# Scores and query products of an attention kernel, taken in turns by TensorE

## The chip, the core and the metric

The kernel runs on one core of one Trainium2 chip. The metric is the device time of one execution in microseconds. The kernel before takes 651.09 us (median of 3 runs, 650.96 to 652.28). A core has five engines with in-order queues that meet only at semaphores: TensorE (PE; its weight loads are listed as PEld), VectorE (DVE), ScalarE (ACT), GpSimd (POOL) and SyncE (SP), which issues most DMAs. TensorE writes its results into PSUM, eight banks of 128 x 512 fp32 values.

## The reference, cut to what matters

```python
# x: 8 x 128 x 512, context: 8 x 128 x 512; 32 query heads in 4 groups, HEAD_DIM 128
q = (layernorm(x) @ Wq).reshape(b, 128, 4, 8, 128)
k = (concat([context, layernorm(x)], axis=1) @ Wk).reshape(b, 256, 4, 128)
v = (concat([context, layernorm(x)], axis=1) @ Wv).reshape(b, 256, 4, 128)
scores = einsum('bqhgd,bkhd->bhgqk', q, k) / sqrt(128)
out = einsum('bhgqk,bkhd->bqhgd', softmax(scores), v).reshape(b, 128, 32 * 128)
x = x + out @ Wo
# then x + ffn(layernorm(x)): a product with the signs of a 512 x 512 weight, scaled per channel on
# both sides by a softmax router over 8 experts, plus a bias
```

Each fp32 product is made of three products of split operands: high by high, low by high, high by low (`HI`, `LO`; type fp32r). So one score tile of one head (128 queries, 256 keys) is three matmuls with 256 columns.

## The kernel before, in words

A first part projects keys and values for all batches and parks them in DRAM, and makes the queries of the first quad. Then an attention loop goes over 8 quads of four heads (4 groups of 2 quads, number q = 0 to 7) and, in a quad, over 8 batches t = 0 to 7. One pass for (quad, t) is a step. The last quad's steps are written apart (`final_step`, and `final` in `step`), since the feed-forward part is woven in there.

In each step TensorE does, in this order of its queue: `attend` (six matmuls of 512 columns, L1785, attention times values of this batch), `scores` for heads 0 and 1 of the batch three steps ahead (LEAD = 3; six matmuls of 256 columns, which `product` issues at L1622, into `s_bank[0]`), `q_product`, `scores` for heads 2 and 3 (six, into `s_bank[1]`), and `project_out` (twelve matmuls of 512 columns, L1820). `q_product` makes the next quad's queries. It is a two by two block scheme with seven products u = 0 to 6 in place of eight, each for two column halves `h` of six matmuls with 512 columns (L1746): step t takes product t with both halves, steps 6 and 7 take one half each of product 6. The results go to `x_bank` or `proj_bank`, and VectorE and ScalarE add and copy them into the queries qT of the next quad (`c11_add` to `c22_add`, `c_half`, `c_rest`).

Every engine has its own list of work for a step, written out by hand. VectorE's begins (`step` at L1474) with `o_scale` (L1393), `row_max` of the first pair of heads (L1359, waits for the semaphore `s_ready[0]` that the last score matmul raises), `o_rest` (L1182, makes the low half of oT), then, by step, `c_rest` (L1301) or additions, `turn` of the first pair, `row_max` of the second pair, more additions, `turn` of the second pair, `row_recip` and `accumulate` (L1386). `c_rest` finishes a quarter of the next queries for one half of the batches and raises `proj_lo`; units 0 to 7 come in the order t = 2, 3, 5 (two: one before `o_scale`, one after `o_rest`), 7 (two), 0 of the next quad (two). ScalarE's list: `o_half` (oT, L826), `exps` of the first pair (L977), `p_half` (p_high, L826, the high half of the attention weights of the next step), copies, `exps` of the second pair, copies. GpSimd's: `p_rest` (p_low, L673) and then `left_rest` (wq_ring, L703, the low half of a query product's left factor) and sums of weight blocks. SP parks the attention weights in DRAM and fetches them turned.

TensorE waits as follows. `scores` waits for the keys, for the exponentials that last read its bank, and, when the batch three ahead is 0 or 4, for queries: at t = 5 the batch ahead is batch 0 of the next quad, and the second pair waits until four units of `c_rest` are counted in `proj_lo`. `q_product` waits for its left factor (`wq_lo`) and for the earlier user of its bank. `attend` waits for `p_hi` and, ahead of its last two matmuls, for `p_lo`. `project_out` waits for `o_hi` and `o_lo`.

Of the kernel before, what the change touches and what calls it, by code (L numbers as in the profile page):

```python
# [22 lines left out]
HI, LO = 0, 1  # L23
# [4 lines left out]
def xattn_ffn(nc, x, ct, wq, wk, wv, wo, ffn_wt, ffn_b, gate_t, cs, out):  # L28
# [6 lines left out]
    P = 128  # L35
    B, T, D = x.shape
# [5 lines left out]
    KEYS = 2 * T  # L42
# [16 lines left out]
    with es:  # L59
        def sb(stack, name, shape, dt=fp32):  # L60
            return stack.enter_context(nc.sbuf_tensor(name, shape, dt))

        def sem(name):
            return es.enter_context(nc.semaphore(name))
# [53 lines left out]
        with ExitStack() as att:  # L118
# [70 lines left out]
        s_bank, t_bank, proj_bank = bank[0:2], bank[2:4], bank[6:8]  # L189
        x_bank = t_bank  # L190
# [7 lines left out]
                   for i in range(SLOTS)]  # L198
# [27 lines left out]
        wv_hi, wv_lo, wk_hi, wk_lo, wq_hi, wq_lo, wo_hi, wo_lo = (  # L226
            sem(n) for n in ("wv_hi", "wv_lo", "wk_hi", "wk_lo", "wq_hi", "wq_lo", "wo_hi", "wo_lo"))
# [8 lines left out]
        proj_ready, proj_hi, proj_lo = sem("proj_ready"), sem("proj_hi"), sem("proj_lo")  # L236

        sum_ready, x_ready, z2_ready = sem("sum_ready"), sem("x_ready"), sem("z2_ready")
        p1_copied, u2_added, u3_added, u4_added, c11_added, c21_added, c22_added, c12_added = (
            sem(n) for n in ("p1_copied", "u2_added", "u3_added", "u4_added", "c11_added", "c21_added",  # L240
                             "c22_added", "c12_added"))
        xs_step, xs_ready, xs_hi, xs_lo, t1_hi, t1_lo = (
            sem(n) for n in ("xs_step", "xs_ready", "xs_hi", "xs_lo", "t1_hi", "t1_lo"))
# [3 lines left out]
        s_ready, max_ready, exp_ready, turned, p_parked, p_in, r_parked, r_in = (  # L247
            [sem(f"{n}{p}") for p in range(2)]
            for n in ("s_ready", "max_ready", "exp_ready", "turned", "p_parked", "p_in", "r_parked",
                      "r_in"))  # L250
# [35 lines left out]
        def step_after(g, qd, t, k):  # L286

            return (g, qd, t + k) if t + k < B else (*quad_after(g, qd, 1), t + k - B)
# [10 lines left out]
        def steps(g, qd, k):  # L299


            return g * (QUADS * B) + (B * qd + k + 1)

        def number(g, qd):

            return g * QUADS + qd

        def split(q, u):

            return HC + PRODUCTS * (q - 1) + u + 1  # L310
# [8 lines left out]
        def queries(q, k):  # L319

            return PRE_UNITS + UNITS * q + k
# [1291 lines left out]
        def _(pe):  # L1613
# [3 lines left out]
            def product(dst, left, right, chunks):  # L1617

                n = 0
                for a, b in ((HI, HI), (LO, HI), (HI, LO)):  # L1620
                    for c in range(chunks):
                        last = nc.tensor.matmul(dst, left(a, c), right(b, c), start=(n == 0),  # L1622
                                                stop=(n == 3 * chunks - 1))
                        n += 1
                return last
# [68 lines left out]
            for u in range(G * NHALF):  # L1694

                g, half = divmod(u, NHALF)
                for kc, src in enumerate((cT, xT)):
                    n = 2 * B + 2 * u + kc
# [14 lines left out]
                        lambda s, c: xT[:, s, c, half * 512:(half + 1) * 512], HC  # L1713
                        ).then_inc(proj_ready, 1)

            def q_product(q, u, heads):

                piled = u in PILED  # L1720
                left, right = q_slot(q, u), q_right[u]
                for h in heads:
                    done = 2 * (q - 1) + h + 1
                    pe.wait_ge(wq_lo, split(q, u))
                    if u == 0:
                        if q > 1:
                            pe.wait_ge(proj_lo, queries(q - 1, h + 5))
                    elif u == 1:
                        pe.wait_ge(proj_lo, queries(q - 1, h + 7))
                    elif u == 2:  # L1730
                        pe.wait_ge(p1_copied, done)
                        pe.wait_ge(xs_lo, 3)
                    elif u == 3:
                        pe.wait_ge(u2_added, done)
                    elif u == 4:
                        pe.wait_ge(u3_added, done)
                    elif u == 5:
                        pe.wait_ge(proj_lo, queries(q, h + 1))
                        pe.wait_ge(t1_lo, 1)
                    else:  # L1740
                        pe.wait_ge(c22_added, done)
                        pe.wait_ge(u4_added, done)
                    n = 0
                    for a, b in ((HI, HI), (LO, HI), (HI, LO)):
                        for c in range(2):
                            last = nc.tensor.matmul((x_bank if piled else proj_bank)[h][:, :],  # L1746
                                                    left[:, a, c, h * P:(h + 1) * P], right[:, b, c, :],
                                                    start=(n == 0), stop=(n == 5))
                            n += 1
                    last.then_inc(x_ready if piled else z2_ready, 1)  # L1750

            def scores(g, qd, t, p):

                if g == 0 and qd == 0 and t == 0 and p == 1:
                    pe.wait_ge(proj_lo, PRE_UNITS + QH - 1)
                    pe.wait_ge(first_lo, 1)
                elif t % HALF == 0:
                    q = number(g, qd)
                    if q > 0 and t == HALF:
                        pe.wait_ge(proj_lo, queries(q, (UNITS, UNITS - 2)[p]))  # L1760
                    else:
                        pe.wait_ge(proj_lo, queries(q, QH * (t // HALF) + 2 * p + 2))
                j = B * number(g, qd) + t
                if p == 0:
                    pe.wait_ge(k_in[j % 2], 16 * (j // 2 + 1))
                pe.wait_ge(exp_ready[p], steps(g, qd, t))
                for i in range(2):
                    h = 2 * p + i
                    last = product(s_bank[p][:, i * KEYS:(i + 1) * KEYS],
                                   lambda s, c: qT[:, s, h, t * T:(t + 1) * T],  # L1770
                                   lambda s, c: kg[:, j % 2, s, :], 1)
                last.then_inc(s_ready[p], 1)

            def attend(g, qd, t):

                j = B * number(g, qd) + t
                pe.wait_ge(v_in[j % 2], 16 * (j // 2 + 1))
                pe.wait_ge(o_lo, steps(g, qd, t))
                n = 0
                pe.wait_ge(p_hi, steps(g, qd, t + 1))  # L1780
                for vs, ps in ((HI, p_high), (LO, p_high), (HI, p_low[:, t % 2])):
                    if n == 2 * KC:
                        pe.wait_ge(p_lo, steps(g, qd, t + 1))
                    for kc in range(KC):
                        last = nc.tensor.matmul(av_bank[:, :], vg[:, j % 2, vs, kc, :], ps[:, :, kc, :],  # L1785
                                                start=(n == 0), stop=(n == 3 * KC - 1))
                        n += 1
                last.then_inc(av_ready, 1)
# [128 lines left out]
            def step(g, qd, t, last):  # L1917
                final, ahead = last and qd == QUADS - 1, step_after(g, qd, t, LEAD)
                attend(g, qd, t)
                scores(*ahead, 0)  # L1920
                if not final:
                    q = number(g, qd) + 1
                    if t < PRODUCTS - 1:
                        q_product(q, t, (0, 1))
                    else:
                        q_product(q, PRODUCTS - 1, (t - (PRODUCTS - 1),))
                scores(*ahead, 1)
                if final:
                    project_first(g, qd, t, (0, 1))
                    project_out(g, qd, t, (2, 3))  # L1930
                else:
                    project_out(g, qd, t, (0, 1, 2, 3))
# [119 lines left out]
```

## Time and profile before

| | before |
|---|---|
| median of 3 runs | 651.09 us |
| profiled execution, whole | 650.49 us |
| its span, first to last instruction | 648.6 us |
| mean granted TensorE clock | 0.999 |
| PE busy | 641.6 us (99%), 3243 matmuls |
| DVE busy | 481.9 us (74%) |
| ACT busy | 372.7 us (57%) |
| POOL busy | 406.3 us (63%) |
| score matmuls, 128 x 256 (L1622) | 768, mean 282 ns |
| query product matmuls, 128 x 512 (L1746) | 588, mean 391 to 392 ns |

The span is the time from the first to the last of the program's instructions; the profiled execution's own time lies around it. A matmul's record is longer than its share of the time, since matmuls are pipelined: what one costs in a run is the time from its start to the start of the next. Times in the rows are us from the start of the span.

### The profile page before, as it was taken

What the parts mean: (1) busy time and instruction counts of PE and PEld (TensorE: products, weight loads), DVE (VectorE), ACT (ScalarE), POOL (GpSimd) and SP (SyncE); (2) the same over time, 40 slices, a digit from 0 to 9 for tenths busy, and PEclk for the clock granted to TensorE, in tenths of its full rate; (3) what the DMA queues carried; (4) which work ended last, traced back from release to release, by engine and by line L of the source; (5) the groups of instructions that cost most, each with busy time, mean ns of one, the idle gap of its engine ahead of it and who ended that gap; (6) DMA issues with size and microseconds to landing.
All of it is one profiled execution on the core that took longest, in us unless ns stands there. A gap on an engine that the chain in (4) does not pass through costs nothing.

```text
span 648.6 us, 10949 instructions
## 1 busy us (share of the span) xinstructions
PE 641.6 (99%) x3243; PEld 541.3 (83%) x3243; DVE 481.9 (74%) x909; ACT 372.7 (57%) x917; POOL 406.3 (63%) x322
## 2 busy tenths in 40 slices
PE   9999999999999999999999999999999999999997
PEld 7888888888888888888888888888888888878876
DVE  5752234668887888788878887888888788988866
ACT  4443323765576467555755575567556655666643
POOL 6556663585595459545854575467547758894686
PEclk9999999999999999999999999999999999999999
DMA  8958555787888787878777877787778787776602
GB/s 281 369 187 298 212 204 202 246 273 255 274 268 272 238 287 261 272 257 278 263 260 264 281 246 268 257 280 260 256 264 281 265 271 263 268 260 230 209 31 88
DMA packets 97163, 162.10 MB, mean 250 GB/s; under 512 B 9168, under 2 KB 50384, under 8 KB 96080
## 3 DMA queue, kind: packets, MB, share of 16 engines
q1 hardware_dynamic: 96816, 161.00, 72.9%
q8 instruction: 27, 0.44, 0.3%
q10 hardware_dynamic: 288, 0.39, 0.2%
q14 instruction: 32, 0.26, 0.1%
HBM read 108.81 MB, written 52.56 MB: 249 GB/s over the span
## 4 chain that ended last, share of the span: by engine, by line
PE 96%; DMA 1%; issue 1%; DVE 1%; SPq 1%; ACT 0%; ACTq 0%; DVEq 0%
PE bank L1820 25%; PE bank L1622 24%; PE bank L1746 21%; PE bank L1785 13%; PE bank L1678 6%; PE bank L1896 2%; PE bank L1655 1%; PE bank L1801 1%; PE bank L1845 1%; DMA p_low<-p_park 1%; PE bank L1632 1%; PE bank L1864 1%; PE bank L1639 1%; PE bank L1837 0%; PE bank L1805 0%
## 5 line engine op out<-in xcount | busy, mean ns | idle before, releaser
L673 POOL TENSOR_TENSOR p_low<-p_low,p_high 128x1024 fp32r<-128x1024 f32 x64 | 153.8, 2403 | 156.1 <-ACT p_high L826 156.1
L1820 PE MATMUL bank<-wo_pair,oT 128*128 128x512 f32 x720 | 176.2, 392 | 0.3 <-POOL wo_pair L709 0.3
L977 ACT ACTIVATE prob<-bank,nmax 128x256 f32<-128x256 f32 x256 | 119.0, 471 | 71.1 <-DVE nmax L1359 66.0
L1820 PEld LDWEIGHTS bank<-wo_pair,oT 128*128 128x128 f32 x720 | 131.1, 189 | 25.7 <-POOL wo_pair L709 1.1
L1622 PEld LDWEIGHTS bank<-kg,qT 128*128 128x128 f32 x768 | 107.9, 190 | 9.5 <-issue 0.2
L1359 DVE TENSOR_REDUCE nmax<-bank 128x2 f32<-128x512 f32 x128 | 87.4, 685 | 37.6 <-PE bank L1622 37.0
L1622 PE MATMUL bank<-kg,qT 128*128 128x256 f32 x768 | 111.5, 282 | 0.0
L1379 DVE STREAM_TRANSPOSE p_turned<-prob 128x512 f32<-128x512 f32 x128 | 90.1, 705 | 25.9 <-ACT prob L977 19.7
L826 ACT ACTIVATE oT<-bank 128x512 fp32r<-128x512 f32 x64 | 38.4, 600 | 111.9 <-DVE bank L1393 111.8
L1746 PE MATMUL bank<-xT,wq_ring 128*128 128x512 f32 x336 | 82.8, 392 | 0.0
L703 POOL TENSOR_TENSOR wq_ring<-raw_a,wq_ring 128x512 fp32r<-128x512 f32 x42 | 54.5, 1297 | 26.2 <-ACT wq_ring L826 26.2
L1746 PEld LDWEIGHTS bank<-xT,wq_ring 128*128 128x128 f32 x336 | 60.9, 189 | 11.1
L1785 PE MATMUL bank<-p_high,vg 128*128 128x512 f32 x256 | 68.7, 390 | 0.0
L826 ACT ACTIVATE p_high<-p_low 128x1024 fp32r<-128x1024 f32 x64 | 67.6, 1056 | 1.4 <-DMA p_low<-p_park 1.4
L1746 PE MATMUL bank<-x_sum,wq_ring 128*128 128x512 f32 x252 | 61.1, 391 | 0.0
L1785 PEld LDWEIGHTS bank<-p_high,vg 128*128 128x128 f32 x256 | 47.9, 188 | 9.7
L1746 PEld LDWEIGHTS bank<-x_sum,wq_ring 128*128 128x128 f32 x252 | 46.0, 188 | 8.7
L1182 DVE TENSOR_TENSOR stage<-bank,stage 128x512 fp32r<-128x512 f32 x32 | 21.8, 686 | 40.6 <-ACT stage L826 40.6
L977 ACT ACTIVATION_READ_ACCUMULATOR prob<-bank,nmax 128x1 f32 x256 | 50.5, 197 | 0.0
L1182 DVE TENSOR_TENSOR oT<-bank,oT 128x512 fp32r<-128x512 f32 x64 | 44.3, 692 | 2.2 <-ACT oT L826 1.4
L1386 DVE TENSOR_TENSOR acc<-bank,acc 128x512 f32<-128x512 f32 x64 | 43.1, 674 | 0.6 <-PE bank L1820 0.6
L826 ACT ACTIVATE stage<-bank 128x512 fp32r<-128x512 f32 x32 | 19.1, 599 | 42.0 <-PE bank L1622 28.7
(132 smaller groups left out, 959.1 us busy)
## 6 DMA issues: line engine op xcount, KB each, us to landing
p_park<-p_turned SPq DMA_DIRECT2D x64, 512.0 KB, 3.6
p_low<-p_park SPq DMA_DIRECT2D x64, 512.0 KB, 5.2
kg<-k_park SPq DMA_DIRECT2D x64, 256.0 KB, 3.0
vg<-v_park SPq DMA_DIRECT2D x64, 256.0 KB, 3.5
raw_a<-in_Wq SPq DMA_DIRECT2D x32, 256.0 KB, 4.7
v_park<-stage SPq DMA_DIRECT2D x8, 1024.0 KB, 4.5
raw_b<-in_Wo SPq DMA_DIRECT2D x32, 256.0 KB, 4.3
k_park<-stage SPq DMA_DIRECT2D x8, 1024.0 KB, 3.9
```

Of the source, the lines that this page charges most:

```text
L673: nc.gpsimd.tensor_tensor(part, part.bitcast(fp32), p_high[:, :].rearrange("p i c q -> p (i c q)"), ALU.subtract).then_inc(p_lo, 1)
L703: nc.gpsimd.tensor_tensor(slot[:, LO], q_left[u], slot[:, HI], ALU.subtract).then_inc(wq_lo, 1)
L826: return nc.scalar.activation(dst, src, ACT.Copy)
L977: ins = nc.scalar.activation(prob[:, p, j], s_bank[p][:, j * KEYS:(j + 1) * KEYS], ACT.Exp, bias=nmax[:, p, j:j + 1], accum_out=esum[:, t ...
L1182: return nc.vector.tensor_tensor(dst, a, b, ALU.subtract)
L1359: nc.vector.tensor_reduce(nmax[:, p], s_bank[p][:, :].rearrange("p (h k) -> p h k", h=2), AX.X, ALU.max, negate=True).then_inc(max_ready[p ...
L1379: nc.vector.transpose(turned_place(j)[:, :, 2 * p:2 * p + 2, :].rearrange("p k h q -> p h k q"), prob[:, p].rearrange("p h (k e) -> p h k ...
L1386: nc.vector.tensor_tensor(acc[:, t], wo_bank[:, :], acc[:, t], ALU.add).then_inc(acc_ready, 1)
L1622: last = nc.tensor.matmul(dst, left(a, c), right(b, c), start=(n == 0), stop=(n == 3 * chunks - 1))
L1746: last = nc.tensor.matmul((x_bank if piled else proj_bank)[h][:, :], left[:, a, c, h * P:(h + 1) * P], right[:, b, c, :], start=(n == 0), ...
L1785: last = nc.tensor.matmul(av_bank[:, :], vg[:, j % 2, vs, kc, :], ps[:, :, kc, :], start=(n == 0), stop=(n == 3 * KC - 1))
L1820: last = nc.tensor.matmul(wo_bank[:, :], oT[:, s, h, :], wo_pair[:, w, h, :], start=((s, w) == TERMS[0] and h == 0), stop=((s, w) == TERMS ...
```

## The change

The six score matmuls of a pair of heads and the six matmuls of one half of a query product are issued in turns, one of each: first score, first query matmul, second score, and so on. Steps with two halves do this with both score groups; steps 6 and 7 with the first group, and the second group stays a run of six. The waits of the scores and of the query product both stand ahead of the first of the twelve matmuls. The last score raises `s_ready`, the last query matmul `x_ready` or `z2_ready`, as before. The order of the terms within each group and all other engines' code are the same. The last quad's step keeps its two runs of scores.

```diff
-            def q_product(q, u, heads):
...
-                for h in heads:
-                    done = 2 * (q - 1) + h + 1
-                    pe.wait_ge(wq_lo, split(q, u))
...
-                    n = 0
-                    for a, b in ((HI, HI), (LO, HI), (HI, LO)):
-                        for c in range(2):
-                            last = nc.tensor.matmul((x_bank if piled else proj_bank)[h][:, :],
-                                                    left[:, a, c, h * P:(h + 1) * P], right[:, b, c, :],
-                                                    start=(n == 0), stop=(n == 5))
-                            n += 1
-                    last.then_inc(x_ready if piled else z2_ready, 1)
+            def q_wait(q, u, h):
...
+            def scores_wait(g, qd, t, p):
...
+            def scores(g, qd, t, p):
+
+                scores_wait(g, qd, t, p)
...
+            def scores_and_queries(g, qd, t, p, q, u, half):
+                piled = u in PILED
+                j = B * number(g, qd) + t
+                left, right = q_slot(q, u), q_right[u]
+                scores_wait(g, qd, t, p)
+                q_wait(q, u, half)
+                for n in range(6):
+                    i, term = divmod(n, 3)
+                    h = 2 * p + i
+                    a, b = ((HI, HI), (LO, HI), (HI, LO))[term]
+                    score = nc.tensor.matmul(s_bank[p][:, i * KEYS:(i + 1) * KEYS],
+                                             qT[:, a, h, t * T:(t + 1) * T], kg[:, j % 2, b, :],
+                                             start=(term == 0), stop=(term == 2))
+                    pair, c = divmod(n, 2)
+                    a, b = ((HI, HI), (LO, HI), (HI, LO))[pair]
+                    query = nc.tensor.matmul((x_bank if piled else proj_bank)[half][:, :],
+                                             left[:, a, c, half * P:(half + 1) * P], right[:, b, c, :],
+                                             start=(n == 0), stop=(n == 5))
+                    if n == 5:
+                        score.then_inc(s_ready[p], 1)
+                        query.then_inc(x_ready if piled else z2_ready, 1)
...
             def step(g, qd, t, last):
                 final, ahead = last and qd == QUADS - 1, step_after(g, qd, t, LEAD)
                 attend(g, qd, t)
-                scores(*ahead, 0)
-                if not final:
-                    q = number(g, qd) + 1
-                    if t < PRODUCTS - 1:
-                        q_product(q, t, (0, 1))
-                    else:
-                        q_product(q, PRODUCTS - 1, (t - (PRODUCTS - 1),))
-                scores(*ahead, 1)
+                if final:
+                    scores(*ahead, 0)
+                    scores(*ahead, 1)
+                elif t < PRODUCTS - 1:
+                    scores_and_queries(*ahead, 0, number(g, qd) + 1, t, 0)
+                    scores_and_queries(*ahead, 1, number(g, qd) + 1, t, 1)
+                else:
+                    scores_and_queries(*ahead, 0, number(g, qd) + 1, PRODUCTS - 1, t - (PRODUCTS - 1))
+                    scores(*ahead, 1)
```

## Rows read from the trace of the kernel before

**Rows 1.** The page, part 1: busy us (share of span) xinstructions of each engine.

```profile
PE 641.6 (99%) x3243; PEld 541.3 (83%) x3243; DVE 481.9 (74%) x909; ACT 372.7 (57%) x917; POOL 406.3 (63%) x322
```

**Rows 2.** Busy time by engine, attention loop up to the last quad; columns in the first line.

```profile
core 0: us, PE busy (x) PEld busy (x) DVE busy (x) ACT busy (x) POOL busy (x), PEclk, DMA share, GB/s
123.02:567.84 444.82, 444.82 (x2270) 379.72 (x2269) 364.16 (x658) 274.99 (x707) 281.50 (x171) 1.00 0.79 266
```

**Rows 3.** Timeline, PE: start us, us, engine, line, op, out<-in; steps t = 5, 6.

```profile
356.51 0.88 PE L1622 MATMUL bank<-kg,qT 128*128 128x256 f32 x6
357.23 2.91 PE L1746 MATMUL bank<-xT,wq_ring 128*128 128x512 f32 x12
359.98 0.88 PE L1622 MATMUL bank<-kg,qT 128*128 128x256 f32 x6
360.69 2.91 PE L1820 MATMUL bank<-wo_pair,oT 128*128 128x512 f32 x12
363.44 1.07 PE L1785 MATMUL bank<-p_high,vg 128*128 128x512 f32 x4
...
364.80 0.88 PE L1622 MATMUL bank<-kg,qT 128*128 128x256 f32 x6
365.51 1.55 PE L1746 MATMUL bank<-xT,wq_ring 128*128 128x512 f32 x6
366.89 0.88 PE L1622 MATMUL bank<-kg,qT 128*128 128x256 f32 x6
367.61 2.91 PE L1820 MATMUL bank<-wo_pair,oT 128*128 128x512 f32 x12
```

**Rows 4.** Timeline, PE, two short windows: second and third score, second and third query matmul.

```profile
364.91 0.40 PE L1622 MATMUL bank<-kg,qT 128*128 128x256 f32 x2
...
365.74 0.62 PE L1746 MATMUL bank<-xT,wq_ring 128*128 128x512 f32 x2
```

**Rows 5.** Timeline, PE, near the start: matmuls that change banks (first_units).

```profile
6.30 4.93 PE L1655 MATMUL bank<-wv_pair,cT 128*128 128x512 f32 x21
```

**Rows 6.** Timeline, all engines, step t = 6: what follows the first scores.

```profile
365.71 0.69 DVE L1359 TENSOR_REDUCE nmax<-bank 128x2 f32<-128x512 f32 x1
...
366.36 0.69 DVE L1182 TENSOR_TENSOR oT<-bank,oT 128x512 fp32r<-128x512 f32 x1
...
367.35 1.06 ACT L826 ACTIVATE p_high<-p_low 128x1024 fp32r<-128x1024 f32 x1
...
368.48 2.40 POOL L673 TENSOR_TENSOR p_low<-p_low,p_high 128x1024 fp32r<-128x1024 f32 x1 [2.70 <-ACT p_high L826]
...
371.04 0.41 PEld L1785 LDWEIGHTS bank<-p_low,vg 128*128 128x128 f32 x2
```

**Rows 7.** Timeline, VectorE, step t = 5: what follows the first scores.

```profile
357.43 0.69 DVE L1359 TENSOR_REDUCE nmax<-bank 128x2 f32<-128x512 f32 x1
...
358.08 0.69 DVE L1182 TENSOR_TENSOR oT<-bank,oT 128x512 fp32r<-128x512 f32 x1
...
358.69 0.68 DVE L1301 SCALAR_TENSOR_TENSOR qT<-bank,qT 128x512 fp32r<-128x512 f32 x1
```

**Rows 8.** Timeline, first step of the loop: a matmul that waits for GpSimd.

```profile
121.52 2.40 POOL L673 TENSOR_TENSOR p_low<-p_low,p_high 128x1024 fp32r<-128x1024 f32 x1 [0.17 <-ACT p_high L826]
...
123.97 0.50 PE L1785 MATMUL bank<-p_low,vg 128*128 128x512 f32 x1
```

**Rows 9.** Timeline, step t = 5: p_low and the first weight load that reads it.

```profile
360.20 2.40 POOL L673 TENSOR_TENSOR p_low<-p_low,p_high 128x1024 fp32r<-128x1024 f32 x1 [3.95 <-ACT p_high L826]
...
364.12 0.19 PEld L1785 LDWEIGHTS bank<-p_low,vg 128*128 128x128 f32 x1
```

**Rows 10.** Timeline, first quad, steps t = 1 and 2: GpSimd's left factors, TensorE's scores.

```profile
131.77 1.33 POOL L703 TENSOR_TENSOR wq_ring<-raw_a,wq_ring 128x512 fp32r<-128x512 f32 x1
...
132.84 0.88 PE L1622 MATMUL bank<-kg,qT 128*128 128x256 f32 x6
...
136.53 2.40 POOL L673 TENSOR_TENSOR p_low<-p_low,p_high 128x1024 fp32r<-128x1024 f32 x1 [2.17 <-ACT p_high L826]
...
139.56 1.29 POOL L703 TENSOR_TENSOR wq_ring<-raw_a,wq_ring 128x512 fp32r<-128x512 f32 x1 [0.63 <-ACT wq_ring L826]
```

More of the change, by code:

```diff
@@ L1714, in q_unit @@
                         ).then_inc(proj_ready, 1)
-            def q_product(q, u, heads):
-                piled = u in PILED
-                left, right = q_slot(q, u), q_right[u]
-                for h in heads:
-                    done = 2 * (q - 1) + h + 1
-                    pe.wait_ge(wq_lo, split(q, u))
[L1725 to L1739, printed above, removed]
-                    else:
-                        pe.wait_ge(c22_added, done)
-                        pe.wait_ge(u4_added, done)
-                    n = 0
-                    for a, b in ((HI, HI), (LO, HI), (HI, LO)):
-                        for c in range(2):
-                            last = nc.tensor.matmul((x_bank if piled else proj_bank)[h][:, :],
-                                                    left[:, a, c, h * P:(h + 1) * P], right[:, b, c, :],
-                                                    start=(n == 0), stop=(n == 5))
-                            n += 1
-                    last.then_inc(x_ready if piled else z2_ready, 1)
@@ L1752, in scores @@
-            def scores(g, qd, t, p):
+            def q_wait(q, u, h):
+                done = 2 * (q - 1) + h + 1
+                pe.wait_ge(wq_lo, split(q, u))
+                if u == 0:
+                    if q > 1:
+                        pe.wait_ge(proj_lo, queries(q - 1, h + 5))
+                elif u == 1:
+                    pe.wait_ge(proj_lo, queries(q - 1, h + 7))
+                elif u == 2:
+                    pe.wait_ge(p1_copied, done)
+                    pe.wait_ge(xs_lo, 3)
+                elif u == 3:
+                    pe.wait_ge(u2_added, done)
+                elif u == 4:
+                    pe.wait_ge(u3_added, done)
+                elif u == 5:
+                    pe.wait_ge(proj_lo, queries(q, h + 1))
+                    pe.wait_ge(t1_lo, 1)
+                else:
+                    pe.wait_ge(c22_added, done)
+                    pe.wait_ge(u4_added, done)
@@ L1772, in scores @@
                 last.then_inc(s_ready[p], 1)
+            def scores_and_queries(g, qd, t, p, q, u, half):
+                piled = u in PILED
+                j = B * number(g, qd) + t
+                left, right = q_slot(q, u), q_right[u]
[16 more added lines that the diff above has]
+                        query.then_inc(x_ready if piled else z2_ready, 1)
             def attend(g, qd, t):
@@ L1919, in step @@
                 attend(g, qd, t)
-                scores(*ahead, 0)
-                if not final:
-                    q = number(g, qd) + 1
-                    if t < PRODUCTS - 1:
-                        q_product(q, t, (0, 1))
-                    else:
-                        q_product(q, PRODUCTS - 1, (t - (PRODUCTS - 1),))
-                scores(*ahead, 1)
+                if final:
[4 more added lines that the diff above has]
+                    scores_and_queries(*ahead, 1, number(g, qd) + 1, t, 1)
+                else:
+                    scores_and_queries(*ahead, 0, number(g, qd) + 1, PRODUCTS - 1, t - (PRODUCTS - 1))
+                    scores(*ahead, 1)
                 if final:
```

## Prediction

> **What bounds the kernel now.** I read the page's part 1 first: TensorE's matmuls cover 641.6 of 648.6 us [rows 1]. Busy matmuls are pipelined, so a full bar need not mean a full engine; the table of stretches comes next. From 123.02 us, where the attention loop starts, to 567.84 us, where the last quad of heads starts, TensorE is busy 444.82 of 444.82 us at a granted clock of 1.00, its full 2.4 GHz [rows 2]. Nothing there ever stops it, so its time is the sum of its start-to-start pitches, and any wait put into its queue lengthens the kernel by its full length. The other engines have room: VectorE 364, GpSimd 282 us of that stretch.
>
> The timeline of TensorE alone gives the order in a step [rows 3]: six matmuls of attention times values (A), six scores (S), the query products (Q), six scores, twelve of the output projection (O). Steps with twelve Q (t = 0 to 5) last 8.28 us, those with six (t = 6, 7) 6.92. Six S take 0.71 us (365.51 − 364.80), six A 1.36 (364.80 − 363.44, 0.227 each), twelve Q 2.75 (0.229 each). The lists of DVE, ACT and GpSimd in the same steps then show what hangs on the first six scores.
>
> **The change.** Instructions, operands and the other engines' code stay. In 7 quads the Q are dealt out among the S: 42 steps with 12 pairs S, Q and 14 steps with 6, so 42 × 12 + 14 × 6 = 588 pairs. Two things change: the pitch of an alternation, and when groups of results are complete.
>
> *The pitch.* No row shows S and Q in turns. The rows at the borders of runs are the nearest [rows 3, 4]. The S after a 512-column matmul is followed after 0.11 us (364.80 to 364.91), later ones after 0.12. The first Q after an S is followed after 0.23 us (365.51 to 365.74), the second after 0.23 to 0.24 (the two of that row end at 366.36, the last lasts 0.39, so it starts at 365.97), and runs after other long matmuls go at 0.227. Alternating banks costs nothing by itself: the 21 matmuls of L1655, which change banks in an uneven order, go at (4.93 − 0.39)/20 = 0.227 [rows 5]. So a pair lies between 0.11 + 0.227 = 0.337 and 0.12 + 0.24 = 0.36. I take the border rows, 0.11 + 0.235 = 0.345, since in an alternation every matmul stands at a border. Six pairs take 2.07 us. A 12-Q step had 360.69 − 356.51 = 4.18 us for S, Q, S and gets 4.14; its O now follows a Q, and I count it at 12 × 0.227 = 2.72 in place of 2.75. That is −0.07 × 42 = −2.9 us. A 6-Q step had 367.61 − 364.80 = 2.81 and gets 2.07 + 0.71 = 2.78: −0.03 × 14 = −0.4. Together −3.3 us. With 0.337 it is (4.04 − 4.18 − 0.03) × 42 + (2.73 − 2.81) × 14 = −8.2; with 0.36 and no gain in O, 0.14 × 42 + 0.06 × 14 = +6.7.
>
> *The first scores are done later.* The last S of the first group started at 365.39 in the step of rows 3 (0.12 before the Q at 365.51). Now five pairs precede it: 364.80 + 5 × 0.345 = 366.53, that is 1.14 us later. VectorE is an in-order queue: o_scale, then row_max of the first pair of heads (L1359, 365.71, 0.04 after that S ends), then o_rest (oT, L1182), which needs nothing of the scores but stands behind it. So row_max and all behind it move by 1.14 us [rows 6, 7]; the second group of scores ends no later than before (five pairs after 2.07: 3.80 us after the first S, before 360.57 − 356.51 = 4.06), so the second half of a step is not late. Three things hang on the first group.
>
> (a) t = 5. Second-group scores of this step are the first of the next quad and wait for the queries of heads 2 and 3; the last of these is c_rest (qT, L1301), behind o_rest on VectorE. It ends at 358.69 + 0.68 = 359.37 [rows 7], TensorE wanted it at 359.98: cover 0.61. Now it ends at 360.51, and TensorE wants it after the first six pairs, at 356.51 + 2.07 = 358.58. What a release costs: GpSimd ended p_low at 123.92; the matmul that waited for it is recorded from 123.97 to 124.47, with its weight load inside, and less the 0.39 of one in a run it acts as if started at 124.08 [rows 8]. So 0.16; I use 0.17. TensorE goes on at 360.68: a wait of 2.10 us. Everything on TensorE stands behind it: the other six pairs and O.
>
> (b) t = 6 and 7. O waits for o_rest. That ended at 366.36 + 0.69 = 367.05 [rows 6], O began at 367.61. Now it ends at 368.19, O could begin at 364.80 + 2.78 = 367.58 and begins at 368.36: 0.78 us. In steps with 12 Q, O comes later by six pairs: o_rest ends there at 358.08 + 0.69 + 1.14 = 359.91, O is due near 360.65; covered.
>
> (c) Same steps. row_max releases ScalarE's exponentials, behind them in its queue stands p_high (L826), and that releases GpSimd's p_low (L673), for which the last two A of the next step wait. Before: p_low ends at 368.48 + 2.40 = 370.88, its weight load stood at 371.04 [rows 6]. A cover of 0.16 us, against 1.14 later. p_low now ends at 372.02, its matmul can run at 372.19; after (b) TensorE is there at 368.36 + 2.75 + 4 × 0.227 = 372.02. A further 0.17. So (b) and (c) make 0.95 us per step, 14 times. In 12-Q steps the same chain has 364.12 − 362.60 = 1.52 us of cover [rows 9], 1.14 fits.
>
> (d) The first quad alone: waits for the Q now stand ahead of the S, 0.71 us earlier. For the left factors that GpSimd makes two steps ahead this is nothing, but in t = 1 and 2 of the first quad it makes them just in time: wq_ring ends at 133.10, while S begin at 132.84 [rows 10]: 133.10 + 0.17 − 132.84 = 0.43. In the next step wq_ring ended at 140.85; p_low ahead of it (end 138.93) is 1.14 + 0.43 late, so it ends at 140.50 + 1.29 = 141.79, plus 0.17, against TensorE at 132.84 + 8.28 + 0.43 − 0.07 = 141.48: 0.48. Together 0.9 us.
>
> Sum: 7 × (2.10 + 2 × 0.95) + 0.9 − 3.3 = 28.0 + 0.9 − 3.3 = +25.6 us. The profiled execution took 650.49 us (1.9 around its span), so 676.1; the median of the runs, 651.09, is 0.6 above it: 676.7.
>
> DMAs are issued by the same code; their chain (park, fetch of p_low) hangs on the end of a step, which moves with TensorE. ScalarE's copies and VectorE's additions of the product chain are used one step later, and in 8 us they find room for a shift of 1.14.
>
> **Rivals.** *Only one kind of wait.* If VectorE's queue or a counter is misread in (a), 14.7 us fall away: 662; without (b) and (c), 13.3: 663.4. For it: I read three chains without a row that shows such a wait. Against: covers of 0.61, 0.56 and 0.16 us against a shift of 1.14 to 2.5.
>
> *The weight load is not hidden behind a short matmul.* A load lasts 0.19 us [rows 9], an S of 0.11 to 0.12 is shorter. If each Q waited out the rest, 0.08 us, a pair would take 0.425: 588 × (0.425 − 0.348) = +45 us, with 28.9 of waits 725. Against it: from the last S to the first Q there is 0.12 only.
>
> *Not slower: the matmuls of a pair overlap.* Two accumulations in two banks could run partly beside each other. The place is the 588 pairs; before, one S and one Q took 4.18/12 = 0.348. The waits of 28.9 us are paid back when a pair saves 28.9/588 = 0.049, so from 0.299 downwards. Against: no 512 columns in the rows take less than 0.227, also where banks change [rows 5], and no S less than 0.11. The Trainium skill ("TensorE: Matmul & The Clock Gate", section "Back-to-back issue gap") gives for streams of weight load and matmul a sustained 131 ns at 512 columns, by pipelining of consecutive matmuls; by that a pair of 0.131 + 0.11 = 0.24 would save 63 us and the kernel would end near 617. The trace disagrees: 0.227 throughout, in runs long enough to be sustained.
>
> **How the numbers follow.** The forecast as summed: 0.80, its own range by the pitch's bounds 650.5 + 28.9 − 8.2 + 0.6 = 672 to 687. One kind of wait only: 0.11. Weight loads bare: 0.04. Overlap: 0.05, of this 0.01 within 0.2%. As a range for 8 in 10 I give 667 to 686: the low end goes halfway to the case of one wait. About 0.2% is what a measurement here can tell from no change; slower 0.95, same 0.01, faster 0.04.
>
> **What would show it.** In the profile after: idle time of TensorE, none before in that stretch, now at three places: matmuls of the scores at t = 5, released by VectorE's qT, 7 of some 2.1 us; O released by oT of VectorE, 14 of 0.8; A released by p_low of GpSimd, 14 of 0.2. Steps t = 0 to 4 of 8.2 us, t = 5 of 10.3, t = 6 and 7 of 7.8. The start-to-start time of a pair settles the pitch. Steps of t = 0 to 4 clearly longer than 8.28, or a pair far from 0.345, would prove that part wrong; a t = 5 without a gap proves (a) wrong.

## The result and the profile after

The changed kernel takes 685.37 us (median of 4 runs, 684.96 to 686.03) against 651.03 of the kernel before: ratio 1.0525, 95% interval 1.0512 to 1.0538, slower. The time lies inside the range of the prediction, 667 to 686, near its upper end and 8.7 us above its number. The profiled execution took 686.03 us, its span 684.2.

Part 1 and the start of part 4 of the page after; the first line answers to [rows 1]:

```profile
PE 656.5 (96%) x3243; PEld 544.2 (80%) x3243; DVE 474.2 (69%) x909; ACT 372.0 (54%) x917; POOL 404.7 (59%) x322
...
PE 90%; DVE 3%; issue 3%; DMA 1%; POOL 1%; ACT 1%; DVEq 0%; ACTq 0%; SPq 0%
```

The number of matmuls is the same and PE has lost three hundredths of its share. Of the chain that ended last PE has 90% in place of 96%, VectorE 3% in place of 1%. Who stopped TensorE, from the list of waits of that engine (line waited for: us in total, times, longest us):

```profile
PE bank L1778 <- DVE qT L1301: 12.3, 7, 1.8
PE bank L1836 <- DVE oT L1182: 7.4, 14, 0.5
...
PE bank L1778 <- POOL wq_ring L703: 0.3, 1, 0.3
PE bank L1778 <- issue: 0.3, 1, 0.3
```

Seven times scores waited for VectorE's qT, fourteen times the output projection waited for oT. The last two lines are the first quad's steps t = 1 and 2, (d) of the prediction; for the second the profile names no releaser ("issue"). The wait for p_low, (c), isn't in this list, as it shows at the weight load, here in a step t = 7:

```profile
387.20 2.41 POOL L673 TENSOR_TENSOR p_low<-p_low,p_high 128x1024 fp32r<-128x1024 f32 x1 [4.16 <-ACT p_high L826]
...
389.66 0.30 PEld L1801 LDWEIGHTS bank<-p_low,vg 128*128 128x128 f32 x2 [0.32 <-POOL p_low L673]
```

GpSimd ends p_low at 387.20 + 2.41 = 389.61, and the load that reads it starts at 389.66. The table of stretches, busy time by engine, answers to [rows 2]: first the loop up to the last quad, then steps t = 1, t = 5 in two quads, t = 6 and t = 7.

```profile
core 0: us, PE busy (x) PEld busy (x) DVE busy (x) ACT busy (x) POOL busy (x), PEclk, DMA share, GB/s
123.02:601.40 478.38, 458.21 (x2270) 381.33 (x2268) 356.26 (x658) 273.93 (x707) 280.06 (x171) 0.99 0.73 248
...
335.83:344.15 8.32, 8.32 (x43) 7.05 (x42) 5.94 (x12) 4.81 (x13) 3.60 (x3) 1.00 0.76 257
...
301.31:311.69 10.38, 8.63 (x43) 7.05 (x42) 7.43 (x16) 4.85 (x13) 4.42 (x4) 1.00 0.69 239
369.11:380.98 11.87, 10.12 (x44) 8.32 (x42) 7.44 (x16) 4.85 (x13) 4.40 (x4) 0.86 0.64 212
...
380.98:388.70 7.72, 7.19 (x37) 5.99 (x36) 5.67 (x9) 3.61 (x10) 3.56 (x3) 1.00 0.78 254
388.70:396.58 7.89, 7.36 (x37) 5.91 (x36) 6.47 (x14) 5.62 (x17) 6.21 (x5) 1.00 0.64 224
```

The stretch of 444.82 us, filled to the end before, is 478.38 us long with 458.21 busy. Steps that lasted 8.28 and 6.92 us now last 8.32 (no wait, slower all the same), 10.38 (1.75 us idle), 7.72 and 7.89. And one step of t = 5 is 1.49 us longer than another with the same idle time: PE *busy* is 1.49 us more and the granted clock 0.86. That is a term the prediction didn't have.

The stop at t = 5 in the timeline of all engines, which answers to [rows 7]:

```profile
372.56 0.69 DVE L1359 TENSOR_REDUCE nmax<-bank 128x2 f32<-128x512 f32 x1 [1.19 <-PE bank L1778]
...
373.17 0.68 DVE L1182 TENSOR_TENSOR oT<-bank,oT 128x512 fp32r<-128x512 f32 x1
...
373.76 0.68 DVE L1301 SCALAR_TENSOR_TENSOR qT<-bank,qT 128x512 fp32r<-128x512 f32 x1
...
374.50 0.42 PE L1778 MATMUL bank<-kg,qT 128*128 128x256 f32 x1 [1.75 <-DVE qT L1301]
```

VectorE itself waits 1.19 us for the first scores, then works through row_max, oT and qT, and 0.06 us after the end of qT TensorE goes on. The step began at 369.11, so row_max stands at 3.45 us of it, against 357.43 − 355.15 = 2.28 before: 1.17 later, 1.14 were forecast. The list counts 1.75 us of idle time, but at full clock such a step is 2.06 longer than one without a wait (10.38 against 8.32). The record of the last matmul before the stop outlasts its share of the time (0.39 against 0.24), and the first score after the stop is followed only after 0.22 us, not 0.11 to 0.12 (in quad 2: 306.70 to 306.92).

The turns themselves, timeline of TensorE in a step without a wait:

```profile
337.19 0.28 PE L1778 MATMUL bank<-kg,qT 128*128 128x256 f32 x1
337.31 0.40 PE L1783 MATMUL bank<-xT,wq_ring 128*128 128x512 f32 x1
337.54 0.28 PE L1778 MATMUL bank<-kg,qT 128*128 128x256 f32 x1
337.65 0.40 PE L1783 MATMUL bank<-xT,wq_ring 128*128 128x512 f32 x1
337.89 0.28 PE L1778 MATMUL bank<-kg,qT 128*128 128x256 f32 x1
338.01 0.40 PE L1783 MATMUL bank<-xT,wq_ring 128*128 128x512 f32 x1
338.25 0.28 PE L1778 MATMUL bank<-kg,qT 128*128 128x256 f32 x1
```

Three pairs take 338.25 − 337.19 = 1.06 us, 0.353 each: a score takes 0.11 to 0.12, a query matmul 0.23 to 0.24. Forecast was 0.345, and in runs a score and a query matmul took 0.348.

Last, the two sides of a stop that was followed by a lower clock (columns as above; PEclk is the third number from the end):

```profile
372.64:374.50 1.86, 0.11 (x1) 0.00 (x1) 1.86 (x4) 1.22 (x5) 0.00 (x0) 1.00 0.92 257
374.71:378.12 3.41, 3.41 (x12) 2.92 (x12) 0.35 (x1) 0.54 (x1) 2.37 (x1) 0.50 0.95 315
```

TensorE stands still up to 374.50, resumes, and from 374.71 it is granted half its clock, 1.2 in place of 2.4 GHz, though it is busy without a break. The Trainium skill ("TensorE: Matmul & The Clock Gate", section "What's actually happening") tells of a clock gate that passes half of the pulses unless a monitor has found the engine busy. The trace agrees as to the half, 0.50 after this stop; a stop of the same length left 1.00 in five of the seven quads.

The whole difference of the profiled executions, 686.03 − 650.49 = 35.5 us, adds up so (8.32 and 6.94 us are the lengths of a step with turns but no wait; 6.94 is t = 6 in the first run below):

| term | forecast | measured |
|---|---|---|
| (a) t = 5, queries of heads 2 and 3 | 14.7 | 7 × (10.38 − 8.32) = 14.4 |
| (b), (c) t = 6 and 7, oT and p_low | 13.3 | 7 × (0.78 + 0.95 + 0.22) = 13.6 |
| (d) first quad | 0.9 | 0.9 |
| pitch of the turns | −3.3 | 0.04 × 42 + 0.02 × 14 = +2.0 |
| half clock after stops, in the quads | none | 2 × 1.49 = 3.0 |
| last quad, after 601.40 | none | 1.8 |

The 0.22 is A's wait for p_low in the step after (t = 0 lasts 8.54). The last quad is 82.78 us long against 80.80; 0.2 of this is the same wait and counted above. The rest stands in its step t = 2: the projection waits 1.0 us for ScalarE (0.5 in the kernel before), whose p_high waited for its DMA, and the clock is at half after it. The sum is 35.7.

### The profile page after: what moved, and what is told of

Read it like the earlier page. It is cut to its first block, busy times and chain, and to the rows that moved or that the text cites. A ratio compares the mean times of both kernels' runs of the same rounds, so it can differ in the third digit from the quotient of the medians.

```text
span 684.2 us, 10964 instructions
## 1 busy us (share of the span) xinstructions
PE 656.5 (96%) x3243; PEld 544.2 (80%) x3243; DVE 474.2 (69%) x909; ACT 372.0 (54%) x917; POOL 404.7 (59%) x322
## 4 chain that ended last, share of the span: by engine, by line
PE 90%; DVE 3%; issue 3%; DMA 1%; POOL 1%; ACT 1%; DVEq 0%; ACTq 0%; SPq 0%
PE bank L1836 24%; PE bank L1783 19%; PE bank L1801 12%; PE bank L1622 11%; PE bank L1778 11%; PE bank L1678 6%; DVE oT L1182 2%; PE bank L1912 2%; PE bank L1817 1%; PE bank L1655 1%; DMA p_low<-p_park 1%; PE bank L1861 1%; POOL wo_pair L709 1%; DVE qT L1301 1%; PE bank L1632 1%
## 5 line engine op out<-in xcount | busy, mean ns | idle before, releaser
L1778 PE MATMUL bank<-kg,qT 128*128 128x256 f32 x588 | 167.4, 285 | 12.8 <-DVE qT L1301 12.3
L1836 PEld LDWEIGHTS bank<-wo_pair,oT 128*128 128x128 f32 x720 | 134.2, 189 | 37.7 <-issue 10.0
L1359 DVE TENSOR_REDUCE nmax<-bank 128x2 f32<-128x512 f32 x128 | 86.0, 675 | 79.6 <-PE bank L1778 79.6
L1778 PEld LDWEIGHTS bank<-kg,qT 128*128 128x128 f32 x588 | 112.3, 191 | 18.0 <-DVE qT L1301 14.5
L1783 PE MATMUL bank<-xT,wq_ring 128*128 128x512 f32 x336 | 123.3, 405 | 0.0
L1783 PE MATMUL bank<-x_sum,wq_ring 128*128 128x512 f32 x252 | 90.0, 398 | 0.0
L1783 PEld LDWEIGHTS bank<-xT,wq_ring 128*128 128x128 f32 x336 | 64.7, 192 | 15.5
L1783 PEld LDWEIGHTS bank<-x_sum,wq_ring 128*128 128x128 f32 x252 | 47.4, 188 | 11.6
L1801 PE MATMUL bank<-p_low,vg 128*128 128x512 f32 x128 | 41.5, 405 | 0.5 <-POOL p_low L673 0.5
```

The costliest lines, as they stand in the source:

```text
L1359: nc.vector.tensor_reduce(nmax[:, p], s_bank[p][:, :].rearrange("p (h k) -> p h k", h=2), AX.X, ALU.max, negate=True).then_inc(max_ready[p ...
L1778: score = nc.tensor.matmul(s_bank[p][:, i * KEYS:(i + 1) * KEYS], qT[:, a, h, t * T:(t + 1) * T], kg[:, j % 2, b, :], start=(term == 0), s ...
L1783: query = nc.tensor.matmul((x_bank if piled else proj_bank)[half][:, :], left[:, a, c, half * P:(half + 1) * P], right[:, b, c, :], start= ...
L1836: last = nc.tensor.matmul(wo_bank[:, :], oT[:, s, h, :], wo_pair[:, w, h, :], start=((s, w) == TERMS[0] and h == 0), stop=((s, w) == TERMS ...
```

## The experiments

The theory after the result: work that doesn't need the scores stands behind row_max of the first scores in VectorE's queue, and TensorE waits for it; where one such wait goes, the next in line comes up. Beside this, turns have a longer pitch, and a stop can be followed by a stretch at half clock. The rivals: alternation as such costs the time; each wait is a cost of its own; the clock falls for another reason than the stop. The kernel before, run beside these, took 650.8 us, and 651.2 beside the turns of query products with the projection and the changed kernel once more.

### VectorE: oT and qT ahead of the first row_max

```diff
                 o_scale(g, qd, t)
-                row_max(*ahead, 0)
                 o_rest(g, qd, t)
+                if t == 5 and not final:
+                    c_rest(q + 1, 3)
+                row_max(*ahead, 0)
...
-                    if t == 5:
-                        c_rest(q + 1, 3)
```

> The changed kernel, but VectorE takes o_rest, and at t = 5 also c_rest of unit 3, ahead of row_max of the first pair. Theory (waits behind row_max, each followed by the next one in line): at t = 5 c_rest(3) then ends at 4.21 us of the step plus 0.17, TensorE is there at 3.48, a wait of 0.9 in place of 1.9; O no longer waits at t = 6, 7, but A of the next step then waits 1.05 us for p_low, as row_max and what follows it come no earlier. Per quad 0.9 + 2.1 of waits and 0.28 of pitch, with 0.9 in the first quad +24: 675 us. If O's wait were a cost by itself, its going would save 14 x 0.53 = 7.4 more: about 667. Clock: if only the long stop of 1.8 us lowers it, granted 1.00 in the loop; if any stop does, as many half-speed stretches as in the changed kernel (two in the quads).

Measured 675.19 us, ratio 1.0376 (1.0356 to 1.0397). The list of TensorE's waits:

```profile
PE bank L1801 <- POOL p_low L673: 11.2, 15, 1.0
PE bank L1778 <- DVE qT L1301: 4.4, 7, 0.6
```

No wait for oT is left. In its place A waits for p_low 14 times, 0.70 to 0.75 us each (the 15th, of 1.0 us, is in the second step of the last quad, where the kernel before has one of 0.5), and the steps show it: t = 6 lasts 6.94 us, t = 7 7.95, the next t = 0 9.34. The rival's 667 is excluded. The mean granted clock of the core is 0.999 in both executions: stops of 0.63 to 0.75 us in every quad, one of 1.0 us in the last quad, and no stretch at half clock after any of them.

### VectorE: the queries early

```diff
                 if t == 5 and not final:
                     c_rest(q + 1, 2)
+                    c_rest(q + 1, 3)
                 o_scale(g, qd, t)
                 row_max(*ahead, 0)
...
-                    if t == 5:
-                        c_rest(q + 1, 3)
```

> The changed kernel, but VectorE takes c_rest of unit 3 right after that of unit 2, at the start of step t = 5, so the queries of heads 2 and 3 are there before TensorE wants them. Theory: only the wait at t = 5 goes, 7 x 2.05 = 14.4 us, and with it the half-speed stretches in quads 3 and 6, 2 x 1.5 = 3.0: 668 us; O still waits 14 x 0.53, p_low 14 x 0.2 at t = 6, 7. Rival (the alternation itself is what costs): 1 or 2 us gained, 684. Rival (half-speed stretches come from the alternation, not from the stop): 671.

Measured 667.18 us, ratio 1.0255 (1.0240 to 1.0270), 18.2 less than the changed kernel; step t = 5 lasts 8.32 us, t = 6 still 7.72. The waits:

```profile
PE bank L1835 <- DVE oT L1182: 7.4, 14, 0.5
```

The wait for qT is gone, that for oT is the same to the tenth. The granted clock of the core is 0.999 to 1.000 in all four executions, where those of the changed kernel have 0.993 to 0.995. So the alternation, which is all still there, neither makes the wait nor lowers the clock. 14.4 us belong to the wait by the steps; the rest, 3.8, is near the 3.0 and 1.8 of lost clock in the profiled execution.

### Both

```diff
                 if t == 5 and not final:
                     c_rest(q + 1, 2)
+                    c_rest(q + 1, 3)
                 o_scale(g, qd, t)
-                row_max(*ahead, 0)
                 o_rest(g, qd, t)
+                row_max(*ahead, 0)
...
-                    if t == 5:
-                        c_rest(q + 1, 3)
```

> As the run before, and o_rest ahead of row_max in every step: neither c_rest nor o_rest stands behind the first scores. Theory: O's wait goes, but A's wait for p_low grows from 0.2 to 1.05 us in its place, 14 times, so that nothing is gained against the run before: 668 to 669 us. Rival (O's wait is a cost by itself): 14 x 0.53 = 7.4 us less than the run before, 660.

Measured 669.25 us, ratio 1.0286 (1.0270 to 1.0301):

```profile
PE bank L1800 <- POOL p_low L673: 11.6, 15, 1.0
```

Taking away 14 waits of 0.53 us gained nothing, it cost 2.1 us against the run before. Steps t = 6, 7 and the next t = 0 last 7.08, 7.95 and 9.38 us on the mean, together 24.41; in the run before 7.71, 7.88 and 8.54, together 24.13. With oT first, row_max starts 3.69 us into step t = 6 in place of 3.44, p_low ends 0.22 later with it, and A of the next step waits for p_low. O's wait was cover for A's. That was step (c) of the prediction, there worked out as 0.17 us behind (b).

### Turns only where nothing hangs on the first scores

In `step` of the changed kernel, with `q_product` of the kernel before put back:

```diff
+            def q_product(q, u, heads):
...
-                elif t < PRODUCTS - 1:
+                elif t < 5:
                     scores_and_queries(*ahead, 0, number(g, qd) + 1, t, 0)
                     scores_and_queries(*ahead, 1, number(g, qd) + 1, t, 1)
                 else:
-                    scores_and_queries(*ahead, 0, number(g, qd) + 1, PRODUCTS - 1, t - (PRODUCTS - 1))
+                    scores(*ahead, 0)
+                    if t < PRODUCTS - 1:
+                        q_product(number(g, qd) + 1, t, (0, 1))
+                    else:
+                        q_product(number(g, qd) + 1, PRODUCTS - 1, (t - (PRODUCTS - 1),))
                     scores(*ahead, 1)
```

> Turns only in steps t = 0 to 4; steps 5 to 7 as in the kernel before. Theory: no wait is left but the two of the first quad (0.9 us); 35 steps are longer by the pitch alone, 8.32 against 8.28, 1.4 us: 653.3, granted clock 1.00. Rival (a pair costs 0.345, as forecast, and the rest of the miss is waits): 35 x -0.07 = -2.4 + 0.9: 649.5.

Measured 653.81 us, ratio 1.0051 (1.0034 to 1.0067). Step t = 1 lasts 8.32 us, t = 5 8.28 as before. Of the 3.0 us the steps show 35 × 0.04 = 1.4 of pitch and 0.9 of the two waits of the first quad, which stay. The turns by themselves make the kernel a little slower; the forecast pitch of 0.345 is excluded.

### Late scores without turns

```diff
+            def q_product(q, u, heads):
...
                 elif t < PRODUCTS - 1:
-                    scores_and_queries(*ahead, 0, number(g, qd) + 1, t, 0)
-                    scores_and_queries(*ahead, 1, number(g, qd) + 1, t, 1)
+                    q_product(number(g, qd) + 1, t, (0,))
+                    scores(*ahead, 0)
+                    scores(*ahead, 1)
+                    q_product(number(g, qd) + 1, t, (1,))
                 else:
-                    scores_and_queries(*ahead, 0, number(g, qd) + 1, PRODUCTS - 1, t - (PRODUCTS - 1))
+                    q_product(number(g, qd) + 1, PRODUCTS - 1, (t - (PRODUCTS - 1),))
+                    scores(*ahead, 0)
                     scores(*ahead, 1)
```

> No turns at all: runs of six, but in the order A, Q of half 0, S of heads 0 and 1, S of heads 2 and 3, Q of half 1, O (t = 6, 7: A, Q, S, S, O), so that the first scores are as late as in the changed kernel (0.2 us later) and nothing alternates. Theory (lateness is what costs): at t = 5 TensorE wants the second scores at 3.43 us of the step, c_rest ends at 5.52 + 0.17, a wait of 2.26; O waits 0.94 and A 0.24 at t = 6, 7; per quad 4.62, less 0.16 for one border fewer in each step, 7 times, and 0.9 in the first quad: 683 us, and half-speed stretches after the long stops, 1.5 us each, two or more: 683 to 690. Rival (alternation costs): near the kernel before, 651 to 653.

Measured 685.43 us, ratio 1.0537 (1.0506 to 1.0567): as slow as the changed kernel without a single turn. The waits are the same two, longer by the later scores:

```profile
PE bank L1622 <- DVE qT L1301: 13.9, 7, 2.0
PE bank L1851 <- DVE oT L1182: 10.6, 14, 0.8
```

This settles the main cause: not the alternation but when the first six scores are complete. The two waits of the first quad, of 0.3 us each, are both released by GpSimd's wq_ring in this run, as (d) has it. A step without a wait lasts 8.26 us here, and one of the seven stops, of 2.0 us each, was followed by half clock.

### A longer stop at t = 5

The changed kernel, with

```diff
-                    if t == 5:
-                        c_rest(q + 1, 3)
...
                 turn(*ahead, 0)
+                if t == 5 and not final:
+                    c_rest(q + 1, 3)
```

> The changed kernel with c_rest of unit 3 still later at t = 5: behind the turn of the first pair, so the stop there grows from about 1.8 to 2.9 us of idle TensorE. Waits alone: 7 x 1.2 = 8.2 us more than the changed kernel. Clock: if the share of stops that end in a half-speed stretch grows with their length, more than two of seven quads show one, 1.5 us each: 695 to 701; if it doesn't, 693.5; if the two stretches had nothing to do with the stop, they stand elsewhere.

Measured 703.42 us, ratio 1.0813 (1.0749 to 1.0878). The seven steps t = 5 are three sorts; one of each (columns as in the tables above):

```profile
237.05:248.61 11.56, 8.63 (x43) 7.05 (x42) 7.51 (x16) 4.85 (x13) 4.42 (x4) 1.00 0.68 224
306.03:319.11 13.08, 10.15 (x43) 8.24 (x42) 7.51 (x16) 4.85 (x13) 5.30 (x5) 0.87 0.61 202
376.53:390.73 14.20, 11.27 (x43) 9.15 (x42) 7.51 (x16) 4.84 (x13) 5.40 (x5) 0.76 0.55 186
```

In all of them TensorE is idle for 2.93 us. One step kept its clock, two lost 1.52 us to it, four 2.6 to 2.7. In the quad of the third row the clock is at half from 382.10 on, 1.0 us before TensorE goes on at 383.10. With 1.75 us of idle time it was two of seven, with 2.0 one of seven, with 0.5 to 0.8 none. So a stop costs its length and, if it is long, can cost a stretch at half clock besides; the expected 701 is passed a little, as the longer stretches were not expected.

### Turns of two

Turns in t = 0 to 4 alone, as above, in the order score, score, query, query:

```diff
-                for n in range(6):
+                for kind, n in ((0, 0), (0, 1), (1, 0), (1, 1), (0, 2), (0, 3), (1, 2), (1, 3),
+                                (0, 4), (0, 5), (1, 4), (1, 5)):
...
```

(Kind 0 issues a score, kind 1 a query matmul.)

> As the run with turns in t = 0 to 4 alone, but two scores, two query matmuls and so on, half as many borders. If a fixed cost stands at each border (0.0067 us per pair of borders against the in-run pitches 0.120 and 0.227), steps of 0 to 4 fall from 8.32 to 8.28: 652.4 with the first quad's waits. If the cost is of a kind that runs of six show too (0.020 for their pair of borders), 8.30 to 8.34, 653 to 654.

Measured 650.85 us, ratio 1.0003 (0.9992 to 1.0014). Step t = 2 lasts 8.26 us, less than in the kernel before. TensorE's timeline:

```profile
332.75 0.40 PE L1795 MATMUL bank<-kg,qT 128*128 128x256 f32 x2
332.99 0.63 PE L1803 MATMUL bank<-x_sum,wq_ring 128*128 128x512 f32 x2
...
336.93 0.62 PE L1855 MATMUL bank<-wo_pair,oT 128*128 128x512 f32 x2
```

Twelve pairs in 336.93 − 332.75 = 4.18 us, 0.348 each, 0.005 less than in single turns; with O after a query matmul the step gains 0.02. Both expectations missed: half as many borders gave back more than half of what the single turns cost, 0.005 of the 0.0067 us per pair that stand in the expectation. A fixed price per border does not describe it.

### Turns of equal length

The kernel before, the two halves of a query product in turns, 512 columns each, in two banks:

```diff
+                for n in range(6):
+                    pair, c = divmod(n, 2)
+                    a, b = ((HI, HI), (LO, HI), (HI, LO))[pair]
+                    for h in range(2):
+                        last = nc.tensor.matmul((x_bank if piled else proj_bank)[h][:, :], ...
```

> The kernel before, but the two halves of a query product taken in turns, one matmul of each (512 columns both, two banks), at t = 0 to 5; scores in runs as before. If alternation costs only where lengths differ, steps stay 8.28 us: 650.8. If changing banks and operands costs as it does between S and Q, 12 x 0.003: 8.32, 652.5.

Measured 651.58 us, ratio 1.0005 (0.9993 to 1.0018); the step lasts 8.28 us as before.

Next, turns between six query matmuls and six of the output projection, so that tiles and weights change too:

```diff
+                for n in range(6):
+                    query = nc.tensor.matmul((x_bank if piled else proj_bank)[1][:, :], ...
+                    h, term = divmod(n, 3)
+                    last = nc.tensor.matmul(wo_bank[:, :], oT[:, s, h, :], wo_pair[:, w, h, :], ...
```

> The kernel before, but at t = 0 to 4 the six query matmuls of half 1 and the first six of O are taken in turns, after the second scores: 512 columns both, but other tiles, other weights and other banks. If single turns cost only where lengths differ, steps stay 8.28 us, 650.8. If it is the change of tiles, 12 x 0.003 us: 8.32, 652.

Measured 650.63 us, ratio 0.9992 (0.9981 to 1.0002), steps of 8.28 us. So neither banks nor tiles nor weights cost anything in turns of equal length; of what was run, only single turns of 256 and 512 columns cost something.

### The changed kernel once more

> The changed kernel once more. Theory: the waits are the same to 0.05 us (7 of 2.05 at t = 5), while the quads that show a half-speed stretch are others, or another number of them, since equal stops meet the clock's monitor at other moments: 682.3 plus 1.5 us for each. Rival (something in quads 3 and 6 lowers the clock): again quads 3 and 6.

Measured 684.35 us (682.86 to 685.74), ratio 1.0516 (1.0495 to 1.0536). TensorE's waits are the same, 12.3 us in 7 and 7.4 in 14. Two of its steps t = 5, in quads 2 and 4:

```profile
301.00:311.34 10.34, 8.59 (x44) 7.05 (x42) 7.38 (x16) 4.86 (x13) 4.37 (x4) 1.00 0.71 240
436.52:448.43 11.91, 10.16 (x44) 8.34 (x43) 7.44 (x16) 4.86 (x13) 4.48 (x4) 0.86 0.66 224
```

Only quad 4 has a stretch at half clock this time, not 3 and 6. The stops are there in every quad, what follows them is not fixed. The four executions have spans of 681.1, 680.9, 682.9 and 683.9 us at mean clocks of 0.997, 0.997, 0.995 and 0.993. One stretch of 3.41 us at half clock takes 3.41 × 0.5/681 = 0.0025 from the mean, which fits one, one, two and three stretches; only the first execution was profiled. Executions without such stops mostly have 0.999 or 1.000; a few (one of the eight with a query product's halves in turns, one of the twelve below) have 0.997. None of these was profiled, so what stands ahead of the lower clock there is not known.

### All scores first

The other direction, from the kernel before: both score runs right after A, the queries of heads 2 and 3 finished at the end of step t = 4.

```diff
                 scores(*ahead, 0)
+                scores(*ahead, 1)
                 if not final:
                     q = number(g, qd) + 1
...
-                scores(*ahead, 1)
...
                 row_recip(*ahead)
+                if t == 4 and not final:
+                    c_rest(q + 1, 2)
+                    c_rest(q + 1, 3)
```

(The two calls of `c_rest` at t = 5 go.)

> The other way round than the change: all twelve scores in one run right after A, then the query products, then O, and on VectorE c_rest of units 2 and 3 at the end of step t = 4, so that the second scores of t = 5 have their queries. Theory: no wait appears; each step has one border between short and long matmuls fewer, 0.020 us (12 Q after a Q or S: 2.72 against 2.75, less 0.007), 56 steps: -1.1 us, 649.7, ratio 0.998. Rival (the second scores now wait at t = 5 or in the first quad): 651 to 653.

Measured 649.72 us (median of 12 runs), ratio 0.9986, 95% interval 0.9976 to 0.9997: 1.0 us less than the kernel before beside it (650.75). The interval comes close to 1; the steps show the gain more clearly. TensorE's timeline of a step:

```profile
348.30 1.59 PE L1621 MATMUL bank<-kg,qT 128*128 128x256 f32 x12
349.73 2.91 PE L1745 MATMUL bank<-x_sum,wq_ring 128*128 128x512 f32 x12
352.48 2.88 PE L1819 MATMUL bank<-wo_pair,oT 128*128 128x512 f32 x12
355.19 1.07 PE L1784 MATMUL bank<-p_high,vg 128*128 128x512 f32 x4
```

O takes 355.19 − 352.48 = 2.71 us where [rows 3] had 2.75, the twelve scores 1.43, twice the 0.71 of a run of six. A step is 8.26 us long, in place of 8.28. The gain is small, but its size is that of one border between short and long matmuls fewer per step.

## Why the prediction was right, and where it missed

*What bounds the kernel*: right. TensorE had no idle time to give, and each wait came through in full.

*(a), (b), (c), (d)*: right in place and in size, and in the engine that releases, as far as the profile names one (for the second wait of (d) only the run with late scores does). 28.9 us were forecast, 28.9 measured, the single terms within 0.3. "The queries early" and "both" show that they are causes and stand behind one another as worked out; "late scores without turns" shows that lateness is all they need. What carried this was the reading of VectorE's queue: not what row_max feeds, but what stands behind it.

*The pitch*: missed, also in sign. The step that failed is "I take the border rows, 0.11 + 0.235 = 0.345, since in an alternation every matmul stands at a border". The pair measured 0.353: −3.3 us were forecast, +2.0 came. The first short matmul after a run of long ones is early (0.11); after a single long one that advantage was not kept (0.117 on the mean, 0.353 − 0.236), while the long one took 0.236 on the mean, near the 0.24 of the upper bound. Here a row at the border of a run told of what the run before it had made. The bounds of 0.337 and 0.36 held. O after a query matmul came out as forecast, at 2.72.

*The clock*: a term that was missing. The prediction had waits of 2.1 us and the granted clock of 1.00 in [rows 2], and asked only for the waits' length. The profile after shows 3.0 us in the quads and most of 1.8 in the last one.

*The number*: partly luck. The profiled execution took 9.9 us more than the 676.1 of the sum; 5.3 of this are the pitch (from −3.3 to +2.0) and 4.8 the clock and the last quad, for which the prediction had nothing. With the measured pitch alone the sum is 682.0 for the median. That 685.37 still lies inside the range is owed to the width left for the pitch, which took up the clock as well.

*The rivals*: one kind of wait only: excluded by the list of waits, which has both. Bare weight loads, a pair of 0.425: excluded by 0.353. Overlap of a pair: excluded, a pair is longer, not shorter. The 131 ns of the Trainium skill ("TensorE: Matmul & The Clock Gate", section "Back-to-back issue gap"), which the prediction weighed there, are not seen in any run here; alternating 512-column matmuls go at 0.227 like those in runs.

What stays open is why single turns of 256 and 512 columns cost 0.005 us more per pair than turns of two. Banks, tiles and weights are excluded, at equal lengths, by two runs; a fixed price per border by a third. No run looked into the weight loads alone. Open too is why one stop of 1.75 us is followed by half clock and the next of the same length is not.

## What to carry to other kernels

When an engine fills its time, look in every other engine's queue for work that stands behind the result you are about to make later, though it doesn't need it: that work, not the consumer of the result, sets the new waits. Where a wait goes, compute the next one in line before counting a gain. Group matmuls of equal length, and put a first result early rather than spread it over a longer stretch.

## What the runs showed of the hardware

A stop of TensorE can cost more than its length. After 1.75 us of idle time the granted clock fell to half in two of seven quads in one execution and in one of seven in another, after 2.0 us in one of seven, after 2.93 us in six of seven, and after 0.5 to 0.8 us in none; where it fell, 1.5 to 2.7 us of lost work came on top. One stop of 1.0 us in the last quad, in the step where matmuls of 8 columns stand ahead of it, was also followed by half clock in one execution and not in two others with a stop of 0.96 or 0.97 us there.

Short and long matmuls in single turns are slower than in runs, turns of two are not: 0.353 against 0.348 us per pair.
